# A longer lead of scores and maxima, and a moved normalisation, in two joined attention layers

### Which function is being tuned?

```python
def _L2_xattn_ref(hidden_states, audio_kv, audio_attention_mask, Wq, Wk, Wv, Wo, ln_gamma, ln_beta, gate):
    HEADS, HEAD_DIM = 16, 16
    a = _layer_norm(audio_kv, ln_gamma, ln_beta)
    Q, K, V = ...                       # projections, split in 16 heads
    scores = jnp.einsum('bhtd,bhsd->bhts', Q, K) * scale
    scores = jnp.where(mask, scores, jnp.float32(-jnp.inf))
    attn = jax.nn.softmax(scores, axis=-1)
    out = jnp.einsum('bhts,bhsd->bhtd', attn, V)
    out = out.transpose(0, 2, 1, 3).reshape(B, Tt, D) @ Wo.T
    return hidden_states + jnp.tanh(gate) * out

def _L3_xattn_ref(hidden_state, encoder_hidden_state, encoder_attention_mask, Wq, bq, Wk, bk, Wv, bv, Wo, bo, gamma, beta):
    NH, KVH, HD, EPS = 32, 8, 8, 1e-06
    q, k, v = ...                       # projections with bias; 32 query heads share 8 key heads
    scores = jnp.einsum('bkgld,bksd->bkgls', q, k) * scale + encoder_attention_mask[:, :, None, :, :]
    attn = jax.nn.softmax(scores, axis=-1)
    out = jnp.einsum('bkgls,bksd->bkgld', attn, v)
    x = out.transpose(0, 3, 1, 2, 4).reshape(b, l, H) @ Wo + bo + hidden_state
    mu, var = jnp.mean(x, axis=-1, keepdims=True), jnp.var(x, axis=-1, keepdims=True)
    return (x - mu) * jax.lax.rsqrt(var + EPS) * gamma + beta
```

### Which lines change?

The scores of a pair are issued four pairs ahead of the turn instead of three (`LEAD`), with seven score buffers instead of six. Ahead of a piece VectorE takes the maxima up to five or six heads beyond the turn instead of three. ScalarE copies the sums right behind the piece that makes them, no longer one head later. Three placing pieces move ahead of the first turn, the output pieces of layer 3 stand at other heads, and VectorE's normalisation of the first three sequences (with its place after the maxima in a list `later`) becomes GpSimd's, seven and nine heads behind the output projection; scale and offset follow at 11 and 13 instead of 9 and 11.

```diff
--- before.py
+++ after.py
@@ -1305,7 +1305,7 @@
 SMALL = {2: Small(16, 16, 16, 16 ** -0.5, 2), 3: Small(32, 8, 8, 1.0 / float(np.sqrt(np.float32(8.0))), 1)}
 BIG = 3e38
 N2, N3 = B * SMALL[2].H, B * SMALL[3].H
-LEAD = 3
+LEAD = 4
 HEADS = N2 + N3
 QUADS = HEADS // 4
 
@@ -1342,7 +1342,7 @@
 
     opening = [('XT2', 0, c) for c in range(NC)] + [('CT', 0, c) for c in range(NC)] + [('Q', 2, 0, 0)] + [('AT', 0, c) for c in range(NC)]
     opening += [('Q', 2, 0, 1), ('K', 2, 0, 0)] + stack_pieces(2, 0, 0) + stack_pieces(2, 0, 1)
-    second = [('XT2', 1, 0), ('XT2', 1, 1), ('AT', 1, 0), ('AT', 1, 1), ('K', 2, 0, 1)]
+    second = [('XT2', 1, 0), ('XT2', 1, 1), ('AT', 1, 0), ('AT', 1, 1), ('K', 2, 0, 1)] + stack_pieces(2, 0, 2)
     behind = {}
 
     def put(at, pieces, step=1):
@@ -1351,20 +1351,21 @@
             behind[at] = p
             at += step
 
-    put(0, stack_pieces(2, 0, 2) + [('V', 2, 0, 0), ('V', 2, 0, 1)] + stack_pieces(2, 0, 3))
+    put(0, [('V', 2, 0, 0), ('V', 2, 0, 1)] + stack_pieces(2, 0, 3))
     put(8, [(kind, 2, 1, c) for kind in 'QK' for c in range(NC)] + [('CT', 1, 0), ('CT', 1, 1)] + stack_pieces(2, 1, 0) + stack_pieces(2, 1, 1))
     put(20, output_pieces(2, 0) + [('XT3', 0)] + stack_pieces(2, 1, 2) + stack_pieces(2, 1, 3) + [('V', 2, 1, 0), ('V', 2, 1, 1)]
         + [('K', 3, 0, 0), ('SK', 3, 0, 0), ('SK', 3, 0, 1)])
     put(36, output_pieces(2, 1) + [('XT3', 1), ('Q', 3, 0, 0), ('Q', 3, 0, 1), ('SQ', 3, 0, 0), ('SQ', 3, 0, 1), ('V', 3, 0, 0)]
         + stack_pieces(3, 0, 2) + stack_pieces(3, 0, 3)[:1])
     put(51, output_pieces(2, 2) + [('XT3', 2)] + stack_pieces(3, 0, 3)[1:] + [p for g in range(4, 8) for p in stack_pieces(3, 0, g)])
-    put(67, output_pieces(2, 3) + [('XT3', 3), ('K', 3, 1, 0), ('Q', 3, 1, 0), ('Q', 3, 1, 1)]
+    put(66, output_pieces(2, 3) + [('XT3', 3), ('K', 3, 1, 0), ('Q', 3, 1, 0), ('Q', 3, 1, 1)]
         + [(kind, 3, 1, g) for kind in ('SK', 'SQ') for g in range(8)] + [('V', 3, 1, 0)] + output_pieces(3, 0), 2)
-    put(133, output_pieces(3, 1), 3)
-    put(165, output_pieces(3, 2) + output_pieces(3, 3)[:2], 3)
+    put(134, output_pieces(3, 1), 4)
+    put(162, output_pieces(3, 2), 2)
+    put(178, output_pieces(3, 3)[:2], 4)
     ending = output_pieces(3, 3)[2:]
 
-    pe = [('F', p) for p in opening] + [('S', 0), ('S', 1)] + [('F', p) for p in second] + [('S', 2)]
+    pe = [('F', p) for p in opening] + [('S', 0), ('S', 1)] + [('F', p) for p in second] + [('S', 2), ('S', 3)]
     for i in range(HEADS):
         pe.append(('T', i))
         if i in behind:
@@ -1395,21 +1396,16 @@
         while maxima <= min(n, HEADS - 1):
             dve.append(('max', maxima))
             maxima += 1
-            for when, what in list(later):
-                if maxima > when:
-                    dve.append(what)
-                    later.remove((when, what))
-
-    later = []
     for kind, p in pe:
         if kind == 'S' and p == 2:
             act.append(('shift', 2))
         if kind == 'T':
             at = p
             act.append(('exp', p))
-        if kind == 'A' and p == QUADS - 1:
-            at = HEADS
+        if kind == 'A':
             act.append(('keep', p))
+            if p == QUADS - 1:
+                at = HEADS
         if kind == 'F':
             if p == ('V', 2, 0, 0):
                 act.append(('gate', 0))
@@ -1419,21 +1415,17 @@
                 if p == ('K', 2, 0, 1):
                     max_to(1)
                 elif at >= 0:
-                    max_to(at + LEAD)
+                    max_to(at + (5 if at % 2 else 6))
                 dve.append(('E', p))
                 if p == ('Q', 2, 0, 0):
                     dve += [('mask', 0), ('normalise', 1)]
                 if p[:2] == ('OP', 3):
                     dve.append(('moments', p[2]))
-                    if at < HEADS:
-                        later.append((at + 5, ('final', p[2])))
-                    else:
+                    if p[2] == B - 1:
                         dve.append(('final', p[2]))
         if at >= 0 and at < HEADS and (kind == 'T' and at not in behind or kind == 'F'):
             if at % 4 == 3 and at + 3 < HEADS:
                 act.append(('shift', at + 3))
-            if at % 4 == 2 and at > 4:
-                act.append(('keep', at // 4 - 1))
     return pe, act, dve, bank, earlier, behind
 
 
@@ -1476,7 +1468,7 @@
         v_ones2 = sb("v_ones", [P, 2, 4, SMALL[2].KV, 32])
         q_hi, q_lo, k_hi, k_lo = (sb(n, [P, NC, HALF], F32R) for n in ("q_hi", "q_lo", "k_hi", "k_lo"))
         ring = sb("sums", [P, 2, 8, S])
-        SC, PT = 6, 8
+        SC, PT = 7, 8
         sc, m, pT = sb("scores", [P, SC, 2, S]), sb("neg_max", [P, SC, 2]), sb("prob_T", [P, PT, BANK])
         rec = sb("inv_total", [P, 2, 16])
         bn, mv, ve, rstd = sb("fin_bn", [P, NT, 6]), sb("fin_mean_var", [P, NT, 2]), sb("fin_var_eps", [P, NT]), sb("fin_rstd", [P, NT])
@@ -1526,6 +1518,11 @@
             eng.wait_ge(f_full, number[p] + 1)
 
         R = ROWS.index('L3_xattn_gamma')
+
+        def normed(eng, b, u):
+            j = 2 * b + u
+            eng.wait_ge(rstd_ok, b + 1)
+            eng.tensor_scalar(y[:, b % 2, u, :], chip.x[:, j, :], mv[:, j, 0:1], rstd[:, j:j + 1], ALU.subtract, ALU.mult).then_inc(y_ok, 1)
 
         def scale_norm(eng, b):
             eng.wait_ge(y_ok, 2 * b + 2)
@@ -1859,12 +1856,10 @@
                     dve.tensor_scalar(ve[:, 2 * b:2 * b + 2], mv[:, 2 * b:2 * b + 2, 1], 1e-6, None, ALU.add).then_inc(var_ok, 1)
 
                 def final(b):
-                    dve.wait_ge(rstd_ok, b + 1)
-                    for j in (2 * b, 2 * b + 1):
-                        dve.tensor_scalar(y[:, b % 2, j % 2, :], chip.x[:, j, :], mv[:, j, 0:1], rstd[:, j:j + 1], ALU.subtract, ALU.mult).then_inc(y_ok, 1)
-                    if b == B - 1:
-                        scale_norm(dve, b)
-                        offset_norm(dve, b)
+                    normed(dve, b, 0)
+                    normed(dve, b, 1)
+                    scale_norm(dve, b)
+                    offset_norm(dve, b)
 
                 for kind, what in dve_order:
                     if kind == 'E':
@@ -1954,9 +1949,12 @@
                             add_bias(b)
                         if b < B - 1 and i == position['OP', 3, b] + 5:
                             inverse_deviation(b)
-                        if b < B - 1 and i == position['OP', 3, b] + 9:
+                        for u in range(2):
+                            if b < B - 1 and i == position['OP', 3, b] + 7 + 2 * u:
+                                normed(pool, b, u)
+                        if b < B - 1 and i == position['OP', 3, b] + 11:
                             scale_norm(pool, b)
-                        if b < B - 1 and i == position['OP', 3, b] + 11:
+                        if b < B - 1 and i == position['OP', 3, b] + 13:
                             offset_norm(pool, b)
 
                 clear(spare[0][:, 0:768].bitcast(F32))
```

### What did one profiled run look like?

How to read it: one execution, slowest core, us unless ns; L and a number is a source line. 1 busy time by engine, 2 the same in 40 slices (tenths; PEclk the granted TensorE clock), 3 DMA queues, 4 the chain that set the end, 5 groups by cost and what they waited for, 6 DMA issues and landing times. The chain is left out here.

```text
span 1276.7 us, 20661 instructions
## 1 busy us (share of the span) xinstructions
PE 1149.9 (90%) x7388; PEld 893.4 (70%) x7388; DVE 822.4 (64%) x2019; ACT 637.0 (50%) x1428; POOL 677.4 (53%) x736
## 2 busy tenths in 40 slices
PE   5999999999999999999999958987589999999895
PEld 4788888887878888888887843443456666667673
DVE  6776666677656766667666555796665545666664
ACT  3655655556645655565554212403135645686672
POOL 3665665567645665566575114473015554565673
PEclk9999999999999999999999979999699999999998
DMA  6210221022101211121101200000020100000000
GB/s 209 67 50 18 67 66 50 18 67 66 60 13 62 67 51 48 36 67 67 49 19 31 68 17 1 0 1 0 1 59 1 35 1 1 2 2 2 10 9 17
DMA packets 35110, 47.05 MB, mean 37 GB/s; under 512 B 3865, under 2 KB 22082, under 8 KB 35010
## 3 DMA queue, kind: packets, MB, share of 16 engines
q1 hardware_dynamic: 34640, 44.83, 11.0%
q10 hardware_dynamic: 370, 0.91, 0.2%
HBM read 44.69 MB, written 1.05 MB: 36 GB/s over the span
## 5 line engine op out<-in xcount | busy, mean ns | idle before, releaser
L444 POOL TENSOR_TENSOR a_prob<-a_prob,a_inv_total 128x512 f32<-128x512 f32 x128 | 144.3, 1128 | 208.0 <-DVE a_inv_total L732 208.0
L1969 POOL TENSOR_TENSOR scores<-scores,neg_max 128x512 f32<-128x512 f32 x144 | 147.8, 1043 | 131.0 <-DVE neg_max L1838 131.0
L637 ACT ACTIVATE a_prob<-psum,a_neg_max 128x257 f32<-128x257 f32 x256 | 119.2, 473 | 94.2 <-DVE a_neg_max L729 93.4
L1761 ACT ACTIVATE prob_T<-psum 128x512 f32<-128x512 f32 x192 | 112.0, 602 | 91.4 <-PE psum L1682 91.3
L1682 PE MATMUL psum<-ident,scores 128*128 128x128 f32 x768 | 114.0, 283 | 0.8 <-POOL scores L1969 0.7
L736 DVE TENSOR_TENSOR a_probT_lo<-psum,a_probT_hi 128x512 fp32r<-128x512 f32 x128 | 88.0, 688 | 32.7 <-ACT a_probT_hi L641 32.2
L1682 PEld LDWEIGHTS psum<-ident,scores 128*128 128x128 f32 x768 | 86.1, 143 | 32.4 <-issue 19.2
L1838 DVE CUSTOM_DVE_ANT_0 scores<-psum,ctx_rows 128x256 f32<-128x256 f32 x256 | 92.1, 419 | 18.5 <-PE psum L1669 18.5
L566 PE MATMUL psum<-ident,a_prob 128*128 128x128 f32 x512 | 77.8, 274 | 24.1 <-DVE a_probT_lo L736 21.5
L566 PEld LDWEIGHTS psum<-ident,a_prob 128*128 128x128 f32 x512 | 60.0, 140 | 44.6 <-issue 20.9
L729 DVE TENSOR_REDUCE a_neg_max<-psum 128x2 f32<-128x514 f32 x128 | 87.2, 681 | 1.2 <-PE psum L486 1.2
(11 more groups left out here) (346 smaller groups left out, 3343.9 us busy)
## 6 DMA issues: line engine op xcount, KB each, us to landing
wk_raw<-in_L_xattn_wk SPq DMA_DIRECT2D x16, 512.0 KB, 6.4
wq_raw<-in_L_xattn_wq SPq DMA_DIRECT2D x16, 512.0 KB, 5.7
wv_raw<-in_L_xattn_wv SPq DMA_DIRECT2D x16, 512.0 KB, 3.8
wo_raw<-in_L_xattn_wo SPq DMA_DIRECT2D x16, 512.0 KB, 4.0
ctx_rows<-in_ctx SPq DMA_DIRECT2D x3, 512.0 KB, 4.1
x_rows<-in_x SPq DMA_DIRECT2D x2, 512.0 KB, 9.7
ctx_rows<-in_mask_Bx1xSxS_ff SPq DMA_DIRECT2D x1, 1024.0 KB, 5.4
out_dram<-x_rows SPq DMA_DIRECT2D x4, 256.0 KB, 2.1
```

What stands on the lines that cost most here:

```text
L444: pool.tensor_tensor(prob[:, m % 4, :, 0:S], prob[:, m % 4, :, 0:S], rtot[:, m % 4, :].unsqueeze(2).to_broadcast([P, 2, S]), ALU.mult)
L637: act.activation(prob[:, m % 4, q, 0:S + 1], s_bank(g)[:, q, 0:S + 1], ACT.Exp, bias=negm[:, m % 4, q:q + 1], accum_out=tot[:, m % 4, q:q ...
L1761: act.activation(pT[:, i % PT, :], t_bank(i), ACT.Exp, scale=1.0 if on_scalar(i) else -1.0).then_inc(exp_ok, 1)
L1969: pool.tensor_tensor(sc[:, i % SC, :, :], sc[:, i % SC, :, :], m[:, i % SC, :].unsqueeze(2).to_broadcast([P, 2, S]), ALU.subtract).then_in ...
```

### How fast was the old version?

| | us |
|---|---|
| three runs | 1277.89, 1278.29, 1281.12 |
| the profiled execution | 1278.61 |
| its span | 1276.7 |
| TensorE matmul busy, whole span | 1149.9 (90%) |
| VectorE, ScalarE, GpSimd busy | 822.4, 637.0, 677.4 |
| mean granted clock of TensorE | 0.975 of full speed |

### What did the forecast say?

The prediction took TensorE to bound the joined last layers, the last 330 us. It summed 8 us from gaps, 2 us of clock and 4 us in layer 2 to 14 us off 1278.3, so 1264 us, range 1256 to 1272.

### What happened to the run time?

The kernel now needs 1.7% less time.

The kernel after took 1257.14 us (median, 1256.52 to 1258.88) against 1278.15 us of the kernel before on the same chip: a ratio of 0.9833, 95% interval 0.9815 to 0.985, or 21.0 us less. The prediction was 1264 us with a range of 1256 to 1272, and 14 us of gain, so the time fell near the low edge of the range and the gain was half as large again as forecast.

A forecast was written before the change was run, and what follows sets the result against it.

The forecast's parts named there:

- Three gaps behind the output projections: Layer 3: TensorE lost 3.1 us in each, blamed on VectorE waiting for GpSimd's reciprocal deviation; 8 of 9.3 us expected back.
- 2 us of clock: Layer 3: the gaps were said to lower the granted clock to 0.91 and 0.81; 2 us counted as returned.
- About 4 us in layer 2 from the longer lead: Layer 2: TensorE's 8.9 us of idle time put down largely to small waits for maxima; about 4 us saved.
- The copies ahead of the next exponential: ScalarE: copies of sums before the next exponential cost nothing, as it is busy only 20 to 24 of each 40 us.
- The way to a slower kernel that the prediction named: Each of 48 copies holds ScalarE, delaying banks 0.3 us; 14 us lost, 4 us of collisions, 1283 us; chance of slower 0.04.
- Six half-size operations for GpSimd: GpSimd gains six half-size operations from the normalisation, among many spare microseconds; no time was counted for them.
- The final chain stays: End of the kernel: the final chain behind the last turn was claimed to stay, with no gain counted.

### Why was the prediction right in its range, and where its reasons failed?

**What made the kernel faster.** Two things whose gains add up, nearly equal in size. (The stage is the joined last two layers, their heads are counted from 0 to 191 and 0 to 63 belong to layer 2; the sums are what TensorE makes of four heads' exponentials and values.) ScalarE's copies of the sums, moved right behind the sums, gave 9.3 us alone (1268.45 against 1277.71 us), 8.6 of them in layer 2. The longer lead of scores and maxima gave 11.2 us alone (1267.24 against 1278.39 us), 9.5 of them behind head 126 in layer 3, where the three gaps were. Together that is 20.5 us; the whole change measured 21.0 us. The split is known to some 2 us: in the profiled executions the stage was 11.0 us shorter with the copies alone, 8.9 with the lead alone and 19.2 with the whole change. Neither the moved normalisation nor the new places of the output pieces shows as a gain: put back one at a time, the last exponential still came 19.3 us earlier than before, as in the whole change (19.2).

So the prediction's 14 us, 1264 us in a range of 1256 to 1272, met the measured 1257.14 us partly by luck. Its largest miss was a cost put at nothing that was a gain of 9.3 us, and the range is wide enough to hold 1270.39 us too, the time of the whole change with the copies late again.

**Three gaps behind the output projections, 8 of 9.3 us and 2 us of clock: the size held, the cause was half wrong.** The prediction wanted this much back where TensorE stood idle in layer 3. From head 126 to head 191 the change won 10.4 us, where 10 had been counted, and the idle time in the three gaps fell from 9.3 to 1.8 us. The two terms were less good than their sum: over the whole stretch TensorE's idle time fell from 9.5 to 3.4 us, 6.1 instead of the 8 counted, and its busy time from 77.5 to 73.2 us, 4.2 instead of the 2 us put down to the clock (mean granted clock 0.94 before, 1.00 after). But the prediction took VectorE's wait for the reciprocal deviation (6.4 us in three times) to be the cause, and gave the normalisation to GpSimd as the first cure. With the normalisation alone on GpSimd the time was 1276.59 us against 1278.39, a ratio of 0.9995 whose interval spans 1: VectorE's wait was gone and TensorE waited 1.9 us for maxima behind head 126 instead of 8.4, but its turns now waited 6.6 us for GpSimd. With the lead alone, and VectorE still normalising, 9.5 us came. VectorE waited because GpSimd still had subtractions ahead of the deviation, and those waited for maxima that stood behind the projection's eviction and moments on VectorE. The timeline of the kernel before shows it behind the first projection: GpSimd idle 4.39 us for a maximum, two subtractions, the deviation, and only then the normalisation.

```profile
1179.42 2.04 POOL L1969 TENSOR_TENSOR scores<-scores,neg_max 128x512 f32<-128x512 f32 x2 [4.39 <-DVE neg_max L1838]
...
1181.42 0.73 POOL L1918 TENSOR_TENSOR fin_rstd<-fin_var_eps,minus_half 128x2 f32<-128x2 f32 x1
...
1182.19 0.74 DVE L1864 TENSOR_SCALAR ctx_normed_T<-x_rows,fin_mean_var,fin_rstd 128x256 f32<-128x256 f32 x2 [2.15 <-POOL fin_rstd L1918]
```

Taking the maxima earlier, which the prediction named second (and called five or six pairs where it is heads), loosens the knot: with the longer lead alone VectorE no longer waits for the deviation and TensorE waits 3.0 us for maxima behind head 126. What the clock gave was not isolated; the granted clock in the three gaps was 1.00, 0.91 and 0.81 before and 1.00 in all three after. That the gaps lowered it is not shown: the first gap had the same 3.1 us of idle time at 1.00.

**About 4 us in layer 2 from the longer lead: the step that failed.** This term was mis-sized by half, and the cause was wrong altogether. Up to head 63 the lead alone gave nothing (0.6 us later; head 0 came 1.2 us later), and the copies alone gave 8.6 us. The prediction saw idle time on TensorE in layer 2 and put it down to late maxima, without asking what ended it. The trace of the kernel before had the answer. These are TensorE's waits from 960 to 1090 us, up to head 63, where L1632 is placing, L1650 the output projection, L1637 the turning of sums, L1669 the scores and L1749 the copies; two smaller groups, 0.8 us in two times, also waited for copies:

```profile
PE psum L1632 <- ACT sums L1749: 4.2, 8, 0.8
PE psum L1650 <- ACT sums L1749: 1.2, 2, 0.6
...
PE psum L1637 <- ACT sums L1749: 0.6, 1, 0.6
...
PE psum L1669 <- DVE neg_max L1838: 0.4, 1, 0.4
```

That is 6.8 us in 13 waits for copies and 0.4 us in one for maxima. Here is the view of the copies' line in the kernel before, with who waited for it, us in total and times:

```profile
L1749 ACT ACTIVATE sums<-psum x48: 373/378/390, 976.3 to 1263.4; 128x256 f32<-128x256 f32 x48
...
  PE psum L1632: 4.7, 9
  PE psum L1637: 1.8, 3
...
  PE psum L1650: 1.2, 2
...
  PE psum L1569: 0.5, 1
...
  PE psum L1614: 0.3, 1
```

Added over the lines shown, these are 8.5 us in 16 waits over the whole stage. With the copies alone moved, TensorE's idle time from head 0 to head 63 fell from 9.5 to 3.7 us; the other 2.9 us of the 8.6 are shorter busy time for the same matmuls, at a granted clock of 1.00 in both, which no wait accounts for. In the kernel after, one wait for a copy, of 0.6 us, is left. In one instance before the change the sums were ready at 1050.02 us and their copy began at 1052.95, behind an exponential and the eviction of a projection, while the bank stayed taken and TensorE's next piece stood 0.61 us; with the copies alone moved, the same copy began 0.07 us after its sums and the piece did not wait.

**The copies ahead of the next exponential, counted at nothing: no cost, but the main gain in layer 2 was here.** Between 945 and 1240 us ScalarE now waits 40.9 us for sums, but its waits for turns fell from 84.3 to 33.9 us; the sum of the two fell, and no exponential came later for it (with the copies alone moved, every head was on time or earlier). The argument was made from busy shares (20 to 24 of each 40 us). A share says whether an engine has room; it doesn't say whether a bank is held by something that stands too far back in its order. The way to a slower kernel that the prediction named, 0.3 us lost for each of 48 copies because ScalarE would stand before them, had the sign of this term wrong: moving the copies alone gained 9.3 us.

The Trainium skill, "Perfetto Trace Analysis", section "Optimizing Tensor Performance", has matmul groups rotate through different PSUM banks so that the eviction of one overlaps the matmuls of the next. This kernel did rotate, and the trace adds a condition: with four banks and a copy 2.9 us behind its sums, the overlap ended in a wait of TensorE. The Trainium skill, "PSUM — Partial Sum Buffer", section "Engine vs sequencer instructions", says that ScalarE's queue is strictly first in, first out; the trace agrees, as the copy started only behind the eviction before it, at 1052.95 us.

**Six half-size operations for GpSimd, covered by its idle time: wrong in size, harmless in the end.** Each normalisation of 256 columns took 1.22 us, 7.3 us in all, more than a full subtraction of 512 columns (1.04 us). In the kernel after the chain that ended last runs through GpSimd from 1167.6 to 1181.3 us, 13.7 us of subtractions with the four steps of one normalisation between them, and TensorE took it over only at 1181.4 us. TensorE's turns waited 1.5 us for subtractions behind head 126. That it didn't cost more because the maxima, and so the subtractions, now had a lead to spend, is a reading and not shown by a run.

**The final chain stays: right.** From the last exponential to the end it was 15.15 us before and 15.16 us after.

**What stays open.** 1.8 us of the profiled difference lie ahead of the stage, where no code differs. Which part of the longer lead did it (scores one pair further ahead, a seventh buffer, or maxima taken earlier) was not separated. And the whole change with its copies late again lost 13.3 us (1270.39 against 1257.14 us), 4 us more than the copies gave alone (the kernels of this comparison were timed on different occasions, with 1278.39 and 1278.15 us for the kernel before). 2.8 of these came between heads 63 and 126. There its code differs from the kernel with the lead alone, which lost nothing there, only in that from head 66 on the pieces stand one head earlier: with late copies these new places cost, with early ones they did not. Named waits for copies in that stretch grew only from 1.1 to 1.7 us, so most of the 2.8 us has no wait to its name.

### What carries over to other kernels?

Where an engine has small gaps, ask for each buffer that goes round when it was full, when its reader started, and what stood before that reader in its own engine's order; a reader that is queued behind work not yet made holds the buffer for as long as that takes, whatever the busy shares say. Where two engines seem to wait for each other, look for the work that could have been done before either began to wait: here moving an operation from one to the other only renamed the wait, and giving the pipeline more lead took most of it away. When a change bundles several edits, follow one event (here each head's exponential) through the traces of the single edits: its curve shows which edit acts in which stretch. And set windows over the whole stretch as well as over the gaps: here a part of the gain and a fall of the clock lay between them.

### What did the runs show that was not expected?

GpSimd's subtraction with a mean and a factor per partition (256 columns, fp32) took 1.22 us, and its subtraction of two tensors with 512 columns 1.04 us; the same normalisation took VectorE 0.41 us. Here half the columns did not halve GpSimd's time, as the form of the operation changed with them. GpSimd's groups in the kernel after from 1120 to 1250 us, and VectorE's of the last sequence from 1248 us on:

```profile
L1967 POOL TENSOR_TENSOR scores<-scores,neg_max 128x512 f32<-128x512 f32 x71 | 72.7, 1040 | 19.1 <-DVE neg_max L1835 19.0
L1525 POOL TENSOR_SCALAR ctx_normed_T<-x_rows,fin_mean_var,fin_rstd 128x256 f32<-128x256 f32 x6 | 7.3, 1223 | 0.0
```

```profile
L1525 DVE TENSOR_SCALAR ctx_normed_T<-x_rows,fin_mean_var,fin_rstd 128x256 f32<-128x256 f32 x2 | 0.7, 410 | 0.8 <-POOL fin_rstd L1913 0.8
```
